# Two layers of attention and experts on one core: quarters, band projections and single score groups of the first pass at other steps

**Profiler page.** One profiled execution on the slowest core, in us unless ns is written; L12 is line 12 of the kernel. 1 busy time (PEld: TensorE's weight loads), 2 busy tenths in 40 slices (PEclk: granted clock), 3 DMA queues, 4 the chain that ended last, 5 costly groups with the idle time before them and its releaser, 6 DMA issues.

```text
span 4803.0 us, 142075 instructions
## 1 busy us (share of the span) xinstructions
PE 3700.2 (77%) x64161; PEld 2990.3 (62%) x64161; DVE 2630.3 (55%) x6134; ACT 1349.4 (28%) x1909; POOL 1298.6 (27%) x1400
## 2 busy tenths in 40 slices
PE   4777777777777767658888898888888888799950
PEld 2555555555555545457777787777777877676630
DVE  6566565555565542246656666666666656653322
ACT  1333333333333323212222222222222222223310
POOL 3232233232222223331221222122212221202237
PEclk9999999999999989879999998999999999899985
DMA  3333333333433315333333312333333123304333
GB/s 74 81 73 66 64 67 65 83 73 76 77 66 64 62 39 152 115 66 68 69 64 62 66 49 45 59 69 69 63 61 64 46 43 69 72 19 135 127 106 101
DMA packets 262142, 346.54 MB, mean 72 GB/s; under 512 B 51832, under 2 KB 225880, under 8 KB 256864
## 3 DMA queue, kind: packets, MB, share of 16 engines
q1 hardware_dynamic: 223968, 250.64, 26.3%
q0 software_dynamic: 31424, 85.75, 5.8%
q10 hardware_dynamic: 6144, 1.06, 0.1%
HBM read 185.35 MB, written 150.91 MB: 70 GB/s over the span
## 4 chain that ended last, share of the span: by engine, by line
PE 51%; DVE 26%; issue 9%; ACT 5%; DMA 4%; POOL 3%; SPq 1%; ACTq 0%; DVEq 0%; POOLq 0%
PE ps L1934 5%; DVE mcol L1404 5%; PE ps L1903 5%; DVE negmax L1178 5%; DVE cm L1408 4%; PE ps L1899 4%; PE ps L1925 3%; PE ps L1912 3%; PE ps L1918 3%; PE ps L1840 3%; DVE negmax L1226 3%; ACT probs L841 3%; POOL probs L783 2%; PE ps L1660 2%; PE ps L2024 2%
## 5 line engine op out<-in xcount | busy, mean ns | idle before, releaser
L930 ACT ACTIVATE probs<-ps 128x1024 f32<-128x1024 f32 x512 | 524.3, 1024 | 1553.3 <-PE ps L1925 1553.3
L1903 PE MATMUL ps<-q_stack,rel_stack 128*128 128x32 bf16 x16384 | 829.7, 193 | 73.4 <-issue 73.4
L1903 PEld LDWEIGHTS ps<-q_stack,rel_stack 128*128 128x128 bf16 x16384 | 629.7, 101 | 62.5 <-issue 62.5
L1404 DVE TENSOR_REDUCE mcol<-ps 128x256 f32<-128x1024 f32 x512 | 626.6, 1224 | 57.6 <-PE ps L1903 41.0
L1178 DVE TENSOR_REDUCE negmax<-ps 128x1 f32<-128x384 f32 (+6 forms) x528 | 408.5, 798 | 165.5 <-PE ps L1601 162.1
L1408 DVE TENSOR_REDUCE cm<-ps 128x2 f32<-128x256 f32 x512 | 216.5, 423 | 375.9 <-PE ps L1912 367.9
L1899 PE MATMUL ps<-k_stack,probs 128*128 128x32 bf16 x8192 | 370.5, 178 | 60.9 <-DMA k_stack<-scr_rel_q 41.1
L841 ACT ACTIVATE probs<-ps 128x512 f32<-128x512 f32 (+2 forms) x512 | 338.9, 702 | 224.3 <-PE ps L1644 221.7
L1899 PE MATMUL ps<-k_stack,o_raw_win 128*128 128x32 bf16 x8192 | 369.8, 178 | 29.3 <-issue 20.4
L1899 PEld LDWEIGHTS ps<-k_stack,probs 128*128 128x128 bf16 x8192 | 332.5, 98 | 92.3 <-issue 75.5
L1899 PEld LDWEIGHTS ps<-k_stack,o_raw_win 128*128 128x128 bf16 x8192 | 331.5, 98 | 54.1 <-issue 36.4
(11 more groups left out here) (307 smaller groups left out, 7117.8 us busy)
## 6 DMA issues: line engine op xcount, KB each, us to landing
yd<-probs SPq DMA_DIRECT2D x78, 256.0 KB, 2.2
scr_mla_q<-q_plain SPq DMA_DIRECT2D x96, 128.0 KB, 2.4
scr_mla_k<-k_parts SPq DMA_DIRECT2D x96, 128.0 KB, 2.4
q_stack<-scr_mla_q SPq DMA_DIRECT2D x16, 768.0 KB
k_stack<-scr_mla_k SPq DMA_DIRECT2D x16, 768.0 KB
scr_win_q<-q_plain SPq DMA_DIRECT2D x96, 128.0 KB, 2.4
scr_win_k<-k_parts SPq DMA_DIRECT2D x96, 128.0 KB, 2.4
q_stack<-scr_win_q SPq DMA_DIRECT2D x16, 768.0 KB
```

The costliest lines, as they stand in the source:

```text
L930: nc.scalar.activation(pr[:, :, :, l:l + LB], PS[:, b:b + 2, :].rearrange("p b (k h l) -> p (b k) h l", k=2, h=H), ACT.Exp).then_inc(s_ex[ ...
L1404: v.tensor_reduce(mcol[:, t % 2], src, AX.X, ALU.max).then_inc(s_rm, 1)
L1903: last = mm(out[:, :, 2 * u:2 * u + 2], rel_stack[:, c:c + P], qe[:, :, l0 + 2 * u:l0 + 2 * u + 2], start=False, stop=True, skip_group_che ...
```

**Old kernel.**

| | before |
|---|---|
| time, median of 3 (lowest to highest) | 4805.89 us (4803.95 to 4807.17) |
| the profiled execution: time, span | 4804.83 us, 4803.0 us |
| TensorE matmul busy | 3700.2 us, 77% |
| VectorE busy | 2630.3 us, 55% |
| ScalarE busy | 1349.4 us, 28% |
| GpSimd busy | 1298.6 us, 27% |
| mean granted TensorE clock | 0.914 of full speed |

**Reference program.**

```python
# first layer; xn = layernorm(x)
x = x + window_attention(xn) + ffn(xn)      # ffn: h = xn; h = h + mla(rmsnorm(h, g1)); h = h + moe(rmsnorm(h, g2))

def window_attention(x):                    # causal, a band of 32 keys
    Q, K, V = heads(x @ Wq.T + bq), heads(x @ Wk.T + bk), heads(x @ Wv.T + bv)
    scores = where(band, Q @ K.T / sqrt(8), -inf)
    return merge(softmax(scores) @ V) @ Wo.T + bo

def mla(h):                                 # causal over all 512 keys
    q, c = heads(h @ Wq), h @ Wdkv
    k, v = heads(c @ Wuk), heads(c @ Wuv)
    return merge(softmax(where(causal, q @ k.T / sqrt(8), -1e9)) @ v) @ Wo
```

**Patch.** The first part raises `LEAD` from 4 to 6. ScalarE copies a quarter back at steps 3, 8, 13 and 18 in place of 2, 7, 12 and 17, and TensorE transposes it back at the same steps; the projection of a quarter moves from steps 4, 9, 14 and 19 to 5, 10, 15 and 20, ahead of the transpose of the next quarter. VectorE's normalisations and additions are numbered by `LEAD`, and so come after the maxima of the groups of those steps. The projections of the band's queries and keys move from behind double groups 3 and 5 to behind 4 and 6. Single groups 0 and 1 wait for the maxima of all double groups but the last, in place of all.

```diff
--- before.py
+++ after.py
@@ -51,7 +51,7 @@
     MLA_TWO = [(j, h0, n, n // 2) for j, n in ((0, 8), (1, 4), (2, 2), (3, 2)) for h0 in range(0, HT, n)]
     MLA_ONE = [(j, h0, n, n) for j, n in ((0, 4), (1, 2), (2, 1), (3, 1)) for h0 in range(HT, H, n)]
     NG2, NG = len(MLA_TWO), len(MLA_TWO) + len(MLA_ONE)
-    LEAD = 4
+    LEAD = 6
     SCORED = 3 * HT + HT
     WIN_MAX = [(j, h0) for half in (0, HT) for j in range(NT) for h0 in range(half, half + HT, 4)]
     NS = NT * (P // LB)
@@ -849,7 +849,7 @@
                             act.wait_ge(s_pv["win"], i * 4 - (1 if h == 0 else 0))
                         exp_mla(h, 3 + b, 1, b)
                         s = 3 * h + b
-                        if not first and s < 20 and s % 5 == 2:
+                        if not first and s < 20 and s % 5 == 3:
                             copy_quarter_back(i - 1, "win", s // 5)
                         if not final and s in PROJ_AT:
                             latent_input(i + 1, PROJ_AT.index(s))
@@ -1192,16 +1192,22 @@
                         first_norm_d(1)
                     if n == NG2 - 2:
                         copy_v(i, "win", vs[1], bv0)
+                def quarters(m):
+
+                    if first:
+                        return
+                    if m >= LEAD + 6 and (m - LEAD - 6) % 5 == 0:
+                        add_win_quarter(i - 1, (m - LEAD - 6) // 5)
+                    if m >= LEAD + 1 and (m - LEAD - 1) % 5 == 0 and (m - LEAD - 1) // 5 < NT:
+                        normalise_quarter(i - 1, "win", (m - LEAD - 1) // 5)
+
                 for m, (j, h0, nh, per) in enumerate(MLA_ONE):
                     if m == 1:
                         split_max("mla", 0)
                     max_mla(NG2 + m, j, h0, nh, per, m % 3, 1)
-                    if not first and m >= 5 and m % 5 == 0:
-                        normalise_quarter(i - 1, "win", m // 5 - 1)
-                    if not first and m >= 9 and m % 5 == 4:
-                        add_win_quarter(i - 1, m // 5 - 1)
-                if not first:
-                    add_win_quarter(i - 1, NT - 1)
+                    quarters(m)
+                for m in range(len(MLA_ONE), LEAD + 5 * NT + 2):
+                    quarters(m)
                 split_max("mla", 1)
                 copy_o_raw(i, "mla", 0, 4)
 
@@ -1603,7 +1609,8 @@
                     last.then_inc(s_sc["mla"], 1)
 
                 def mla_group_one(m):
-                    pe.wait_ge(s_mx["mla"], i * NG + NG2 + max(0, m - 2))
+
+                    pe.wait_ge(s_mx["mla"], i * NG + NG2 + (m - 2 if m >= 2 else -1))
                     mla_group(NG2 + m, *MLA_ONE[m], m % 3)
 
                 for n, group in enumerate(MLA_TWO):
@@ -1616,12 +1623,12 @@
                         pe.wait_ge(s_or["win"], i * 4)
                         pe.wait_ge(s_pick, i)
                         rank(0)
-                    if n == 3:
+                    if n == 4:
                         pe.wait_ge(s_qkf["mla"], i * 2 + 2)
                         if not first:
                             pe.wait_ge(s_slot, i)
                         mm(PS[:, 7, :], W["L0_attn_Wq"][:], xn_t[:], start=True, stop=True).then_inc(s_proj["win"], 1)
-                    if n == 5:
+                    if n == 6:
                         pe.wait_ge(s_qkf["win"], i * 2 + 1)
                         mm(PS[:, 7, :], W["L0_attn_Wk"][:], xn_t[:], start=True, stop=True).then_inc(s_proj["win"], 1)
                     if n == 8:
@@ -1675,6 +1682,8 @@
                         s = 3 * h + b
 
 
+                        if not first and s in (5, 10, 15, 20):
+                            project_quarter(i - 1, "win", s // 5 - 1, W["L0_attn_Wo"][:], s_wo)
                         if not first and s < 20:
                             q = s // 5
                             if s % 5 == 0:
@@ -1685,14 +1694,12 @@
                                 elif not final:
                                     pe.wait_ge(s_xnt, i * 2 + 2 + q)
                                 transpose_quarter(i - 1, "win", q)
-                            if s % 5 == 2:
+                            if s % 5 == 3:
                                 if q == 0:
                                     pe.wait_ge(s_cp["mla"], i * 4 + 2)
                                 else:
                                     pe.wait_ge(s_w2, i * 4 - 4 + q)
                                 transpose_quarter_back(i - 1, "win", q)
-                            if s % 5 == 4:
-                                project_quarter(i - 1, "win", q, W["L0_attn_Wo"][:], s_wo)
                         if not final and s in PROJ_AT:
                             if s == PROJ_AT[0]:
                                 pe.wait_ge(s_v["mla"], i + 1)
```

**Effect.** About level: a run takes 0.24% less time than it did.

| | before | after |
|---|---|---|
| time, median of 13 runs each (lowest to highest) | 4802.83 us (4795.35 to 4818.99) | 4792.1 us (4781.67 to 4802.27) |
| ratio after / before, 95% interval | | 0.9976 (0.9965 to 0.9988) |
| profiled execution, span | 4803.0 us | 4793.9 us |
| TensorE / VectorE / ScalarE busy | 3700.2 / 2630.3 / 1349.4 us | 3713.0 / 2619.8 / 1343.5 us |
| mean granted TensorE clock | 0.914 | 0.914 |

The change makes the kernel faster by 0.24%, about 11 us, where 41 us were forecast. The direction holds; the size is a quarter of the forecast.

The account below looks back on a forecast made before the run. In the first pass's shifted scores TensorE was taken to set the pace, VectorE close behind. Terms of 2.7 us an iteration, as 15 x 2.0 + 16 x 0.7 = 41 us, gave 4765 us, range 4738 to 4796 us.

Parts of the forecast that it names:

- 2.7 us an iteration: Sum booked for an iteration: quarters 2.0 us, bank split 0.5 us, LEAD = 6 net 0.2 us.
- 2.0 us from quarters transposed back a step later: Shifted steps, first pass: each transpose back a step later gains 0.5 us a quarter, in 15 iterations of 16.
- 0.5 us from the split bank waits: Before the single groups: groups 0 and 1 start before the last double group's maximum; 0.5 us booked.
- 0.2 us from LEAD = 6: Two groups, about 1 us, leave the shifted steps; shift rows come about 0.8 us later; net 0.2 us.
- TensorE stood about 3 us an iteration for normalised quarters: Shifted steps: 3.0 us in four waits of the transposes back, the longest 0.9 us.
- nearly all of it would go by one step's delay: Shifted steps: nearly all of the 3.0 us should go, a step being about as long as the longest wait.
- a step for 0.95 us: Shifted steps: quarters come five steps and 4.74 us apart, so a step is about 0.95 us.
- VectorE at its limit: Shifted steps: VectorE's maxima, normalisation and addition take 4.2 us for five steps, capping the gain at 0.5 us a quarter.
- the shift rows come later by 0.8 us and that their 2.5 us wait is moved, not filled: Before the shifted steps: ScalarE issues shift rows behind its copy of v, about 0.8 us later; the 2.5 us wait moves.
- 1 us for LEAD in the steps: LEAD = 6 takes two groups, about 1 us, out of the shifted steps, putting them ahead of v's projection.
- VectorE's 0.72 us of idle time: Before VectorE's first single maximum: its 0.72 us there goes with the bank split, booked as 0.5 us.
- forecast to be worth nothing: Band projections: their move is worth nothing, since VectorE has a queue of maxima there.

**Why the time fell by 11 us and not by 41.**

**The main cause.** The forecast was 2.7 us an iteration: 2.0 us from quarters transposed back a step later, 0.5 us from the split bank waits, 0.2 us from LEAD = 6. It let that gain, made in the 24 steps of shifted scores of heads 0 to 7 (the shifted steps) and ahead of them, run on to the end of the iteration. This is the step that failed: its sum has no term for the wait for the second shift rows (heads 8 to 15), which ScalarE issues at the end of the shifted steps. On the mean of the 14 iterations that are neither first nor last, the steps came down from 23.82 to 20.76 us, and 1.46 us of these 3.06 us went into the stretch from that issue to the scores of head 8 (4.88 to 6.34 us). The shift rows, two transfers of 8 KB, are issued while 1.5 MB of the band's stacks and 256 KB of results are in transfer. The stack loads are released by GpSimd's splitting and the stores behind it, not by the shifted steps, and the shift rows landed 49.68 us after the iteration's start before and 49.24 us after, though they were issued at 45.40 and at 43.03 us.

With one wait added to SyncE's program, which held these transfers back until the shift rows had landed, the changed kernel took 4754.09 us; the old kernel with the same hold took 4788.21 us. Between these two the change is worth 34 us; without the hold it is worth 11 us. No other engine's program was touched. The hold moves the store of results as well as the stack loads, and no run separates the two.

That 34 us is near the 41 us forecast is in part luck. With the hold the iterations take 106.65 and 104.07 us, 2.58 us apart where 2.7 us were forecast, but 0.83 us of this stand behind the window maxima (35.43 and 34.60 us), where the change does nothing and the granted clock moves the time. Up to the scores of head 8 the difference is 1.79 us.

Without the hold the account of an iteration is this: 3.06 us less in the shifted steps, 0.82 us more ahead of v's projection and 0.12 us less behind it, which is a gain of 2.36 us; then 1.46 us more in the second wait and 0.08 us more in the rest. That leaves the 0.82 us that were measured (107.19 to 106.37 us).

One iteration of the changed kernel shows it without an experiment. Its TensorE ran the shifted steps at the full clock, 2.4 GHz, in 19.52 us, where 12 of the 14 iterations take 20.6 us or more, and all that went into the stretch behind them, 9.72 us, with the DMA engines busy for 0.70 of it. (View of windows: the stretch, its length, busy us of TensorE, weight loads, VectorE, ScalarE and GpSimd, the granted clock, the DMA share and GB/s.)

```profile
1578.27:1597.79 19.52, 18.16 (x138) 11.92 (x139) 11.86 (x28) 13.92 (x31) 2.85 (x3) 1.00 0.59 127
1597.79:1607.51 9.72, 4.78 (x68) 2.06 (x67) 1.94 (x4) 1.02 (x3) 8.80 (x8) 0.98 0.70 105
```

**The quarters.** That TensorE stood about 3 us an iteration for normalised quarters was right (3.31 us on the mean); that nearly all of it would go by one step's delay was not. With the quarters' new steps alone the wait fell to 2.13 us and the steps by 1.20 us, where 2.0 us were booked. The forecast took a step for 0.95 us, the mean of five. But the step that the transpose back was moved over is a short one, 0.55 us of TensorE's work in one timeline (736.49 to 737.04 us), and the move put VectorE's addition of the previous quarter directly ahead of the normalisation, in three quarters of four, so that there the normalisation ends 1.25 to 1.38 us after the maximum before it begins, against 1.05 to 1.18 us. Nor was it VectorE at its limit that capped the gain: ahead of that maximum it was idle for 0.46 to 0.57 us, waiting for TensorE's scores. With LEAD = 6 as well the wait fell to 1.17 us. The fourth quarter shows most of this, 0.85 us with LEAD = 4 and 0.14 us with LEAD = 6: the single groups are used up two steps earlier, and no maximum is left to take in that step. So the two parts help each other in the steps: 1.20 and 0.99 us less alone, 3.06 us together, of which 2.14 us are this wait and 0.93 us are TensorE's work on the two groups that were moved out.

In time nothing of this is seen: the quarters' new steps alone gave 4788.61 us, and LEAD = 6 with the split bank waits alone 4788.15 us, which is no slower than the whole change at 4792.1 us. What both together save more in the steps is lost in the second wait (5.18 and 4.58 us alone, 6.34 us together).

**LEAD = 6.** The forecast that the shift rows come later by 0.8 us and that their 2.5 us wait is moved, not filled, was right. At the full clock v's projection starts 16.27 us into an iteration before and 17.10 us after, and from issue to first scores all six kernels show 2.47 us. The forecast booked 1 us for LEAD in the steps, which TensorE's 0.93 us bear out, and a further 0.5 us for the split ahead of them. VectorE's 0.72 us of idle time did go, but the delay of v's projection was 0.83 us with the split in place, where 0.8 us less 0.5 us would be 0.3 us. No run had one of the two without the other, so it stays open which was mis-sized.

**The band projections.** They were forecast to be worth nothing, and the forecast's reason, that VectorE has a queue of maxima there, fits. No run moved them alone. They do save TensorE a wait; this is the view of waits over the first pass, before and after:

```profile
PE ps L1623 <- DVE slot_i L1083: 23.1, 15, 1.5
...
PE ps L1630 <- DVE slot_i L1083: 6.5, 15, 0.4
```

But at the full clock v's projection starts at 17.10 us with them moved and at 17.15 us with LEAD = 6 and the split alone. TensorE waits for maxima instead: over the 16 iterations 40.8 us before groups of scores with them moved, 29.7 us without. The loads of the band's stacks, which hang on them, left 33.91 us from the iteration's start on the mean against 34.25 us before, and the first stores ahead of them left at 23.75 us in both.

**The sum.** The 14 full iterations took 11.4 us less together; the first iteration, which has no quarters, took 109.99 us against 107.07 us; the rest gives 0.6 us less. That is the 9.1 us between the two spans. The first iteration took from 107.07 to 110.56 us in the six profiles, the old kernel with the hold among them at 109.39 us, so not all of its 2.9 us is the change's.

**What the clock adds.** The granted TensorE clock moves single stretches by as much as the change does. From the start to v's projection an iteration of before takes 16.27 us where the clock is full and up to 17.7 us at a mean of 0.91; that the quarters' new steps alone showed 17.20 us there, where 16.7 us were expected, is of this kind, since 16.27 us also stands twice among its iterations, at the full clock. The part behind the window maxima shows it as well, 34.4 or 37.2 us for the same work in the kernel before (columns as above):

```profile
562.90:597.30 34.40, 26.48 (x400) 22.82 (x399) 26.09 (x87) 10.42 (x18) 6.58 (x6) 0.97 0.15 25
669.30:706.50 37.20, 29.51 (x401) 26.12 (x399) 26.54 (x87) 10.42 (x18) 6.57 (x6) 0.86 0.14 23
```

In the iteration of before that starts at 706.50 us the granted clock was 0.50 of full from 723.10 to 727.70 us, that is 1.2 GHz, and a 256-column matmul took 0.42 us at 722.64 us, where it took 0.27 us at 721.95 us; TensorE had stood for 3.25 us up to 720.93 us, waiting for maxima. The Trainium skill ("TensorE: Matmul & The Clock Gate", "What's actually happening") has the clock at one of two levels, 1.2 or 2.4 GHz. The traces agree: every record of the granted clock is 0.5 or 1.0, so a mean such as 0.86 is a mixture of the two. Single executions of one kernel differ by 10 us and more either way (4782.29 to 4811.49 us in 25 runs of the unchanged kernel), about as much as this change is worth; with medians of 10 to 13 runs the four small results (0.9976, 0.9984, 0.9982 and 0.9981) can't be ranked among each other.

**What to carry to other kernels.**

Follow a saved microsecond through to the next thing that must arrive, not only to the end of the stage: here the next stage needed a small DMA that lands only near the end of a large one, and another chain of work starts the large one. Look at the DMA share at the end of a stage that is to be shortened. Bulk transfers with slack under way there may be issued behind the small urgent one. Here the last packet of the stack loads came 47 us into the iteration and the window maxima began at 72 us; with the hold it came at 59 us and they began at 69.5 us, and the hold was worth more than the tuning of the steps. Moving a consumer a step later removes its wait only by the length of that step, and only if the same move doesn't put other work between it and its producer.

**What the runs showed of the hardware.**

The two transfers of 8 KB for the second shift rows took 4.3 us on the mean from issue to the last landing before and 6.2 us after, with bulk transfers under way, and 2.5 to 2.7 us without. The packets tell where the 6.2 us go (means of the 14 iterations after, from the iteration's start): issued at 43.03 us, the first of 96 packets of 10 to 20 ns began at 46.18 us, about when the last 16 KB packet of the stack loads ended, at 46.56 us; the last began at 48.45 us, when the packets of the store of results ended too, at 48.28 us; the landing was at 49.24 us. With the hold the first packet began 1.2 us after the issue, the last one 0.9 us later, and the landing followed by 0.6 us. So the shift rows lost time both ahead of their packets, beside the stack loads, and among them, beside the store. In the iteration with the 19.52 us of steps they were issued at 41.24 us; the first packet began at 46.98 us and the last at 48.79 us, and the last landing was at 49.88 us. The 16 KB packets of the bulk loads took about 1.9 us each by their median.

The Trainium skill ("DMA: Bandwidth & Descriptors", "Queues, rings and completion order") says that each DMA engine takes turns between its queues and drains a whole packet, typically some 9 to 17 descriptors, before it switches. The 98 packets of 16 KB are about six to each of 16 engines. If each were a packet of that rule, the shift rows would begin after one of them, an estimate of 1.9 us by the duration in this trace; if those of one load were a packet together, three to an engine, the same rule would allow about 5.7 us, an estimate too. The first packet came after 3.2 us on the mean and 5.7 us at most. The trace doesn't show where a packet of the rule ends, so no run here decides it.

The same section says that the update of a semaphore lands only after all earlier writes of the same DMA engine, across its queues. The landings near the end of the bulk transfers are in line with that; no run here separates it from packets that start late, which the trace shows as well.
